# GpSimd's subtractions moved to VectorE, four expert tiles of batch 0 no longer staged, first EMA over 19 slots

### What does this kernel compute?

```python
ctx = causal_ema(x, tau_ctx)                       # h = alpha * h + b_t
wg = sigmoid(concat([x, ctx]) @ Wg.T + bg)
gated = x * wg
mod = 0.5 + sigmoid(gelu(x @ Wn1.T + bn1) @ Wn2.T + bn2)       # 8 columns
traces = [causal_ema(gated * mod[..., d], tau_raws[d]) for d in range(8)]
temporal = einsum('dbtc,dc->btc', traces, softmax(blend, axis=0))
gate = sigmoid(temporal @ Wtemp.T + btemp)
soma = gelu(x @ Wsoma.T + bsoma)
x = x + layernorm((soma * gate) @ Wout.T) * gamma + beta
# five dense networks on the new x, F = 1024
s0, s1, s2 = [relu(x @ share_wi[i]) @ share_wo[i] for i in range(3)]
a, b = type_idx, type_idx + 1                      # type_idx is 0, 1 or 2; four experts
expert_out = wa * relu(x @ expert_wi[a]) @ expert_wo[a] + wb * relu(x @ expert_wi[b]) @ expert_wo[b]
g = softmax(relu(first_token([expert_out, s0, s1, s2]) @ gate_w1) @ gate_w2)
out = x + expert_out * g[0] + s0 * g[1] + s1 * g[2] + s2 * g[3]
```

### Which lines change?

GpSimd computes nothing any more. The weight rests of batch 0, the EMA inputs of the opening, the third part of the gated block's weights and the rest of x of batch 1 are made by VectorE; the addition of 0.5 to mod moves into the EMA input. The two experts that batch 0 uses are stored from wi and wo as they are split, as the shared networks are, so that only the eight tiles of the two other experts pass through ex; their transfers are issued by GpSimd, and they are rounded and subtracted in fixed slots. Batch 0 has plans of its own: one EMA every 2.5 slots from slot 5 instead of every 2 slots from slot 7.5. In the opening the modulation's matmuls stand between the two halves of the gate, and the context's rest stands ahead of the third weight part on VectorE. The fillers of TensorE ahead of x go from 10 to 20, and 14 are new ahead of the temporal gate.

```diff
-TILES = 4 * NE
+TILES = 8
...
 FIRST_PLANS = {
-    "sync": from_slot(PLAN_SYNC, 8, {4: ["mod"], 5: ["modb0", "modb1"]}),
-    "tensor": from_slot(PLAN_TENSOR, 8, {3.5: ["mod"], 4.5: ["wgate"]}),
-    "scalar": from_slot(PLAN_SCALAR, 8, {0.5: ["x_hi"], 1.5: ["ctx_hi"], 4: ["mod"], 5: ["wgate"]}),
-    "vector": from_slot(PLAN_VECTOR, 7.5, {0.5: ["ctx_scan", "mod_hidden_lo", "x_lo"], 2: ["ctx_lo"],
-                                           6: ["gated"]}),
+    "sync": {**from_slot(PLAN_SYNC, 8, {1: ["mod"], 1.5: ["modb0", "modb1"]}), 34.5: ["next_x"]},
+    "tensor": {0.5: ["mod"], 3.5: ["wgate"], 27: ["tgate"], 30: ["out"], 33.5: ["turn"]},
+    "scalar": {0: ["x_hi"], 0.5: ["mod"], 1.5: ["ctx_hi"], 4: ["wgate"], 25.5: ["temp_hi"], 27.5: ["tgate"], 28.5: ["sg_hi"],
+               31: ["ln_sqrt"], 34.5: ["turn"], 35.5: ["x2_hi"], 37: ["next_x_hi"], 39.5: ["next_ctx_hi"]},
+    "vector": {0: ["mod_hidden_lo"], 0.5: ["ctx_scan", "x_lo"], 2: ["ctx_lo"], 4.5: ["gated"],
+               25.5: ["temp_lo"], 28: ["sg"], 28.5: ["sg_lo"], 30.5: ["ln_stats"], 31.5: ["ln_norm"], 35: ["x2"], 36: ["x2_lo"],
+               37.5: ["next_x_lo"], 38: ["next_ctx_scan"], 39.5: ["next_ctx_lo"]},
     "gpsimd": {},
 }
-
-
-FILLERS = {"x": 10, "out": 3, "normed1": 2, "x2": 7, "gate": 5, "mix": 20}
+for _d in range(D):
+    FIRST_PLANS["vector"][5 + 2.5 * _d] = [f"ema_in{_d}"]
+    FIRST_PLANS["vector"][6 + 2.5 * _d] = [f"ema_out{_d}"]
+
+
+FILLERS = {"x": 20, "temp": 14, "out": 3, "normed1": 2, "x2": 7, "gate": 5, "mix": 20}
 OPEN_SPREAD = 2
-OPEN_VECTOR_INPUTS = {0: 0, 1: 1, 4: 3, 6: 5}
+TILE_ROUNDS = {20: 2, 21: 3, 31: 4, 32: 5, 42: 6, 43: 7}
+TILE_RESTS = {2: 0, 3: 1, 26: 2, 27: 3, 33: 4, 34: 5, 44: 6, 45: 7}
 GATE_PART_SLOT = 31
...
+            def kept_place(split, u):
+                ffn, half = u // 2, u % 2
+                if ffn < NS:
+                    return split[ffn, half]
+                return split[bass.ds(expert["now"] + ffn, 1), half].rearrange("o p f -> (o p) f")
+
             def keep_wi(u):
 
                 sp.wait_ge(wi_ready, u + 1)
-                sp.dma_start(split_wi[u // 2, u % 2], f32(wi[:, u % 2, :, :]).rearrange("p s f -> p (s f)"))\
+                sp.dma_start(kept_place(split_wi, u), f32(wi[:, u % 2, :, :]).rearrange("p s f -> p (s f)"))\
                     .then_inc(wi_kept[u % 2], 16)
 
             def keep_wo(u):
 
                 sp.wait_ge(wo_ready, u + 1)
-                sp.dma_start(split_wo[u // 2, u % 2], f32(wo[:, u % 2, :, :]).rearrange("p s f -> p (s f)"))\
...
-                    if b == 1:
-                        sp.wait_ge(kept[u % 2], 16 * (u // 2 + 1))
+                    if b == 1 and u < 2:
+                        sp.wait_ge(kept[u], 16 * (UNITS // 2))
...
-                    if k % 4 == 1 and m + 1 < 2 * NS:
-                        keep_wi(m + 1)
-                    if k % 4 == 3 and m + 1 < 2 * NS:
+                    if k % 4 == 3 and m + 1 < UNITS:
                         keep_wo(m + 1)
                 if k % 4 == 0 and not (last and m + 1 >= UNITS) and unit_of(b, m + 1)[0] > 0:
                     load_wo(b, m + 1)
                 if k % 4 == 2 and not (last and m + 2 >= UNITS) and unit_of(b, m + 2)[0] > 0:
                     load_wi(b, m + 2)
-                if (j := tile_at(b, k, 5)) is not None:
-                    load_tile(j)
-                if (j := tile_at(b, k, 9)) is not None:
-                    keep_tile(j)
...
-                pe.wait_ge(modh_split, 1)
-                modulation(ps_up[1][:, :]).then_inc(open_mod, 1)
...
                 for m in range(CT):
+                    if m == 1:
+                        pe.wait_ge(modh_split, 1)
+                        modulation(ps_up[1][:, :]).then_inc(open_mod, 1)
...
-                act.wait_ge(open_mod, 1)
-                act.activation(mod[:, :], ps_up[1][0:D, :], ACT.Sigmoid, bias=par[0:D, C_BN2:C_BN2 + 1])\
-                    .then_inc(open_modded, 1)
-
-                act.wait_ge(open_modded, 1)
-                act.activation(mod[:, :], mod[:, :], ACT.Copy, bias=0.5).then_inc(mod_ready, 1)
...
+                for c in range(CT):
+                    if c == 1:
+                        act.wait_ge(open_mod, 1)
+                        act.activation(mod[:, :], ps_up[1][0:D, :], ACT.Sigmoid, bias=par[0:D, C_BN2:C_BN2 + 1])\
+                            .then_inc(mod_ready, 1)
                     act.wait_ge(open_wgate, c + 1)
...
+                for j in range(2):
+                    tile_round(j)
...
+            def wi_rest(u):
+                dve.wait_ge(wi_hi_ready, u + 1)
+                lo(wi_lo[:, u % 2, :], raw_wi[:, u % 2, :], wi_hi[:, u % 2, :]).then_inc(wi_ready, 1)
+
+            def wo_rest(u):
+                dve.wait_ge(wo_hi_ready, u + 1)
+                lo(wo_lo[:, u % 2, :], raw_wo[:, u % 2, :], wo_hi[:, u % 2, :]).then_inc(wo_ready, 1)
+
+            def tile_rest(j):
+                dve.wait_ge(ex_hi_ready, j + 1)
+                lo(ex[:, j % 2, 1, :].bitcast(F32R), ex[:, j % 2, 1, :], ex[:, j % 2, 0, :]).then_inc(ex_lo_ready, 1)
...
+                if b == 0 and k % 4 == 1 and (k + 3) // 4 < UNITS:
+                    wo_rest((k + 3) // 4)
+                if b == 0 and k % 4 == 3 and (k + 5) // 4 < UNITS:
+                    wi_rest((k + 5) // 4)
+                if b * SLOTS + k in TILE_RESTS:
+                    tile_rest(TILE_RESTS[b * SLOTS + k])
+                if b == 0 and k == 30:
+                    expert_weights()
+                if k == (30 if b == 0 else 0):
...
-                    dve.tensor_tensor(open_traces[d % len(open_traces)][:, c, :], modulation, gates[:, c, :], ALU.mult)\
-                        .then_inc(open_in_dve, 1)
+                    dve.scalar_tensor_tensor(open_traces[d % len(open_traces)][:, c, :], modulation, 0.5, gates[:, c, :],
+                                             ALU.add, ALU.mult).then_inc(open_in_dve, 1)
...
+                dve.wait_ge(ctx_hi_ready, 1)
+                lo(both(ct_lo), both(ctxt), both(ct_hi)).then_inc(ctx_split, 1)
+                dve.wait_ge(modh_hi_ready, 1)
+                lo(modh_lo[:, :], modh[:, :], modh_hi[:, :]).then_inc(modh_split, 1)
                 dve.wait_ge(wc_loaded[2], 16)
                 dve.tensor_copy(wc_hi[:, W_PARTS[2]], raw_wc[:, W_PARTS[2]]).then_inc(wc_hi_last, 1)
-                dve.wait_ge(ctx_hi_ready, 1)
-                lo(both(ct_lo), both(ctxt), both(ct_hi)).then_inc(ctx_split, 1)
+                dve.wait_ge(wc_hi_last, 1)
+                lo(wc_lo[:, W_PARTS[2]], raw_wc[:, W_PARTS[2]], wc_hi[:, W_PARTS[2]]).then_inc(wc_ready[2], 1)
                 dve.wait_ge(ident_loaded, 16)
                 for d in range(OPEN_SPREAD):
                     dve.tensor_scalar(select[:, d, :], ones[0:D, :], ident[0:D, d:d + 1], None, ALU.mult)\
                         .then_inc(open_select, 1)
-                dve.wait_ge(modh_hi_ready, 1)
-                lo(modh_lo[:, :], modh[:, :], modh_hi[:, :]).then_inc(modh_split, 1)
                 blend_weights()
-                expert_weights()
...
+                open_input(0)
                 for d in range(D):
-                    for e, place in OPEN_VECTOR_INPUTS.items():
-                        if place == d:
-                            open_input(e)
+                    if d + 1 < D:
+                        open_input(d + 1)
                     open_scan(d)
...
+                dve.wait_ge(open_x1_hi, 1)
+                lo(x2_lo[:, 1, :, :], y[:, 1, :, :], x2_hi[:, 1, :, :]).then_inc(open_x1_split, 1)
...
+                wi_rest(0)
...
+                wo_rest(0)
...
+            wi_rest(1)
...
-            def mixture(b, k, parity, last):
-                m = k // 4
-                if b == 0 and k % 4 == 0 and m + 1 < UNITS:
-                    wo_rest(m + 1)
-                if b == 0 and k % 4 == 2 and m + 2 < UNITS:
-                    wi_rest(m + 2)
-                if (j := tile_at(b, k, 7)) is not None:
-                    tile_rest(j)
-
-            def open_input(d):
-
-
-                if d >= len(open_traces):
-                    pool.wait_ge(open_sum, (d - len(open_traces) + 1) * CT)
-                pool.wait_ge(open_modb[d // 2], 16)
-                for c in range(CT):
-                    pool.tensor_tensor(open_traces[d % len(open_traces)][:, c, :], open_modulation[:, d // 2, d % 2, :],
-                                       gates[:, c, :], ALU.mult).then_inc(open_in_pool, 1)
-
-            def opening():
-                pool.wait_ge(wc_hi_last, 1)
-                pool.tensor_tensor(wc_lo[:, W_PARTS[2]], raw_wc[:, W_PARTS[2]], f32(wc_hi[:, W_PARTS[2]]), ALU.subtract)\
-                    .then_inc(wc_ready[2], 1)
-                pool.wait_ge(gated_ready, CT)
-                for d in range(D):
-                    if d not in OPEN_VECTOR_INPUTS:
-                        open_input(d)
-                wi_rest(0)
-                pool.wait_ge(open_x1_hi, 1)
```

(71 more changed lines are left out.)

### Where does the old version spend its time?

One profiled execution on the slowest core, in us unless ns is written; L12 is line 12 of the kernel. 1 busy time (PEld: TensorE's weight loads), 2 busy tenths in 40 slices (PEclk: granted clock), 3 DMA queues, 4 the chain that ended last, 5 costly groups with the idle time before them and its releaser, 6 DMA issues.

```text
span 1133.9 us, 12353 instructions
## 1 busy us (share of the span) xinstructions
PE 1081.6 (95%) x4706; PEld 863.4 (76%) x4706; DVE 795.3 (70%) x1209; ACT 417.8 (37%) x645; POOL 120.6 (11%) x50
## 2 busy tenths in 40 slices
PE   7599778989899999999999999999999999999998
PEld 5177656868688888888888888888888888888886
DVE  7975997738976499556976589556976589545234
ACT  6255434543234423343234423343234423323221
POOL 2804654512000000000000000000000000000000
PEclk9699989989999999999999999999999999999999
DMA  5048795478845456454655446454645556455550
GB/s 196 28 179 310 292 342 195 184 280 288 313 178 203 150 196 231 149 204 168 223 186 186 168 186 232 157 203 170 223 172 184 183 186 214 159 201 185 205 185 19
DMA packets 37772, 224.30 MB, mean 198 GB/s; under 512 B 4498, under 2 KB 4754, under 8 KB 16082
## 3 DMA queue, kind: packets, MB, share of 16 engines
q1 hardware_dynamic: 37714, 223.52, 54.5%
HBM read 189.82 MB, written 33.69 MB: 197 GB/s over the span
## 4 chain that ended last, share of the span: by engine, by line
PE 80%; DVE 12%; DMA 5%; ACT 1%; issue 1%; SPq 0%; POOL 0%; DVEq 0%; ACTq 0%
PE ps_up L590 12%; PE ps_down L590 11%; PE ps_up L592 11%; PE ps_up L591 11%; PE ps_down L592 11%; PE ps_down L591 11%; PE ps_aux L590 3%; PE ps_aux L592 3%; PE ps_aux L591 3%; DMA split_wi<-ex 2%; DVE trace L1140 2%; DVE trace L1178 2%; DVE temporal L1187 1%; DMA ex<-in_expert_wo 1%; DVE hid_lo L1068 1%
## 5 line engine op out<-in xcount | busy, mean ns | idle before, releaser
L1068 DVE SCALAR_TENSOR_TENSOR hid_lo<-ps_up,hid_hi 128x512 fp32r<-128x512 f32 x320 | 217.6, 683 | 283.3 <-ACT hid_hi L864 281.8
L864 ACT ACTIVATE hid_hi<-ps_up 128x512 fp32r<-128x512 f32 x320 | 191.6, 600 | 480.2 <-PE ps_up L592 479.7
L590 PE MATMUL ps_down<-hid_hi,wo 128*128 128x512 f32 x640 | 256.5, 401 | 17.4 <-DVE hid_lo L1068 13.6
L590 PE MATMUL ps_up<-x_hi,wi 128*128 128x512 f32 (+1 forms) x644 | 257.2, 399 | 2.8 <-DMA wi<-split_wi 2.8
L592 PE MATMUL ps_down<-hid_hi,wo 128*128 128x512 f32 x640 | 254.2, 397 | 0.0
L591 PE MATMUL ps_up<-x_lo,wi 128*128 128x512 f32 (+1 forms) x644 | 252.6, 392 | 0.0
L592 PE MATMUL ps_up<-x_hi,wi 128*128 128x512 f32 (+1 forms) x644 | 252.3, 392 | 0.0
L591 PE MATMUL ps_down<-hid_lo,wo 128*128 128x512 f32 x640 | 250.9, 392 | 0.0
L590 PEld LDWEIGHTS ps_down<-hid_hi,wo 128*128 128x128 f32 x640 | 120.4, 188 | 47.9 <-DVE hid_lo L1068 17.5
L590 PEld LDWEIGHTS ps_up<-x_hi,wi 128*128 128x128 f32 x644 | 121.9, 189 | 30.5 <-DMA wi<-split_wi 3.6
L592 PEld LDWEIGHTS ps_up<-x_hi,wi 128*128 128x128 f32 x644 | 121.9, 189 | 28.5
(11 more groups left out here) (198 smaller groups left out, 988.0 us busy)
## 6 DMA issues: line engine op xcount, KB each, us to landing
wi<-split_wi SPq DMA_DIRECT2D x70, 1024.0 KB, 4.9
wo<-split_wo SPq DMA_DIRECT2D x70, 1024.0 KB, 4.9
modb<-mod_scratch SPq DMA_DIRECT2D x28, 512.0 KB, 4.4
split_wi<-ex SPq DMA_DIRECT2D x8, 1024.0 KB, 8.4
split_wo<-ex SPq DMA_DIRECT2D x8, 1024.0 KB, 9.4
split_wi<-wi SPq DMA_DIRECT2D x6, 1024.0 KB, 8.1
split_wo<-wo SPq DMA_DIRECT2D x6, 1024.0 KB, 9.5
xt<-in_x SPq DMA_DIRECT2D x8, 512.0 KB, 3.7
```

Of the source, the lines that this page charges most:

```text
L590: pe.matmul(ps, w_hi, x_hi, start=start, stop=False)
L864: act.activation(hid_hi[:, k % NU, :], ps_up[k % NU][:, :], ACT.Relu).then_inc(hid_hi_ready, 1)
L1068: dve.scalar_tensor_tensor(hid_lo[:, k % NU, :], ps_up[k % NU][:, :], 0.0, f32(hid_hi[:, k % NU, :]), ALU.max, ALU.subtract).then_inc(hid_ ...
```

### How fast was the old version?

| what | value |
|---|---|
| median of the runs | 1137.7 us |
| the profiled execution's own time | 1135.94 us |
| its span in the trace | 1133.9 us |
| TensorE busy | 1081.6 us, 95% |
| VectorE busy | 795.3 us, 70% |
| ScalarE busy | 417.8 us, 37% |
| GpSimd busy | 120.6 us, 11% (50 instructions) |
| chain of waits by engine | PE 80%, DVE 12%, DMA 5% |
| TensorE busy from 30 to 60 us | 17.94 us, mean granted clock 0.62 |
| TensorE busy from 115 to 175 us | 44.99 us |
| from the first scan of batch 0's EMA beside the slots to its last sum | 113.47 to 175.67 us |
| TensorE waiting for hid_lo from 110 to 182 us | 13.6 us |
| TensorE busy from 400 us to the end | 729.9 of 734 us |

### What was expected?

The prediction took VectorE to bound the first 300 us and TensorE the kernel after 400 us. Opening -13, batch 0 -9 and staging -4 summed to -26 us, giving 1112 us, range 1098 to 1124.

### Faster or slower?

Run time went down by 3.5%.

| kernel | runs | median | range |
|---|---|---|---|
| before | 4 | 1138.32 us | 1136.77 to 1140.05 |
| changed | 4 | 1098.68 us | 1098.17 to 1099.06 |

The ratio is 0.9651 with a 95% interval of 0.9634 to 0.9668: 39.6 us faster by the medians, 37.4 us by the spans of the two traces (1133.9 and 1096.5 us).

The account below looks back on a forecast made before the run.

Parts of the forecast that it names:

- Bound in the first 300 us by VectorE, slowed by GpSimd: First 300 us: VectorE bounds, slowed while GpSimd subtracts; first batch's EMA additions take 1592 ns, undisturbed two-input operations 0.65 us.
- Opening, -13 us: First input to last sum: 39.4 us against 28.5 for VectorE alone, 11 saved; context's rest counted as 2 more.
- Batch 0's EMA, -9 us: EMA slots of batch 0: 18 us lost before; VectorE's 63 us against TensorE's 54 still loses 9, so -9 us.
- Staging, -4 us: Eight tiles fewer: most of TensorE's 3.6 us idle at 235 to 250 us and some near 300 go, -4 us.
- The way to the other side: VectorE's rests between hid_lo may wait for ScalarE's rounding: 17 at 1.8 us, 31 us more, 1143 us; slower: chance 0.04.

### Why was the prediction right, and where its sizes were off?

The main cause of the 39.6 us is that VectorE's operations on two SBUF tensors stood still while GpSimd computed, and GpSimd no longer computes. (SBUF and PSUM are the two memories beside the engines; the matmuls write PSUM. A hid_lo is the rest that VectorE makes once per slot; "hid_lo 10 to 30" is the stretch between the starts of the 10th and the 30th, counted from 0.) With the kernel before left as it was but GpSimd's subtractions beside the slots cut from 1024 to 16 columns, 27.9 us went, and in its trace the EMA stretch of batch 0 (hid_lo 10 to 30) is 21.2 us shorter; with 14 useless subtractions added on GpSimd to the changed kernel, 21.5 us came back, and that stretch, where the change had won 23.2 us, is 21.2 longer. The Trainium skill, SBUF — State Buffer, section "SBUF: two separate sides", says that GpSimd and a VectorE operation with two SBUF inputs take a shared port pair as "an **exclusive lock**, not a bandwidth split". By that rule the trace agrees: EMA additions overlapped by GpSimd took up to 2.89 us instead of 0.67.

Point by point:

- Bound in the first 300 us by VectorE, slowed by GpSimd: right. VectorE was busy 79.1 of 85.4 us in the EMA stretch before.
- Opening, -13 us: right. The rest of batch 0's x2 that starts the slots ended at 78.85 us before and at 64.17 now, -14.7 (VectorE's timelines, before and changed, stand below). The first EMA input came 3.45 us earlier (2 had been counted), the EMA itself took 11.3 less (11), and from the last sum on it takes as long as before, 15.9 us. Of this, 2.7 us are given back by hid_lo 10, in slots where VectorE now carries rests too. The context's rest, which took 4.33 us before, stood beside GpSimd's subtraction of the third weight part (11.79 to 15.32 us), and takes 1.23 now. Of the opening's gain one part alone was tried: with four of the EMA inputs back on GpSimd the changed kernel took 3.5 us more. Another 8.4 us of lengthening are read from the timeline of before, beside four subtractions of 1024 columns; what the new order won by itself is not shown.

```profile
77.38 1.47 DVE L1060 TENSOR_TENSOR x_lo<-x,x_hi 128x512 fp32r<-128x512 f32 x2
```

```profile
62.70 1.47 DVE L1049 TENSOR_TENSOR x_lo<-x,x_hi 128x512 fp32r<-128x512 f32 x2
```

- Batch 0's EMA, -9 us: the mechanism was right and the term too small; this is the step that failed. It said 18 us lost before and 9 still lost after. The 18 came from reading the EMA of before as 113.5 to 175.7 us, 62 us against the 44 us of TensorE's 16 slots. These two times, as in the table of the profile before, are pieces on the chain of waits and not the ends of the EMA: VectorE's timeline has its first input at 109.79 us and the end of its last sum at 181.63, 71.8 us, so that by the same count 28 us were lost. In the changed kernel it ran from 90.17 to 150.36 us, 60.2 us against the 54 of 19.5 slots: 6 lost and not 9. The 3 us between them are those of rounding every piece up: a rest took 1.13 us on the chain, not 1.3, and a hid_lo 0.58 to 0.60 in a row of operations, not 0.65. The marks of hid_lo say the same: between those of slots 10 and 26, 16 slots or 44 us of TensorE, before took 69.4 us and the changed kernel 49.5, 25 lost before and 5 after. Counting the whole stretch with the temporal gate, 23.2 us were won. The spread over 19 slots, which had no term of its own, is worth 4.2 us: with the old spacing put back the kernel took 1102.9 us.

The first input and the last sums of batch 0's EMA on VectorE, before:

```profile
109.79 1.40 DVE L1178 SCALAR_TENSOR_TENSOR temporal<-modb,blend_w,gates 128x512 f32<-128x512 f32 x2
...
180.37 1.26 DVE L1187 TENSOR_TENSOR temporal<-trace,temporal 128x512 f32<-128x512 f32 x2
```

and changed:

```profile
90.17 1.42 DVE L1187 SCALAR_TENSOR_TENSOR temporal<-modb,blend_w,gates 128x512 f32<-128x512 f32 x2
...
149.10 1.26 DVE L1196 TENSOR_TENSOR temporal<-trace,temporal 128x512 f32<-128x512 f32 x2
```

- Staging, -4 us: net -2.9, but by two larger terms. Late in the staging (hid_lo 42 to 58) 9.5 us were won. Halving the tiles alone in the kernel before wins 11.5 there, and cutting GpSimd's subtractions alone wins 8.3: the waits are read as those of a ring of load, rounding, subtraction and store that was too slow for its slots, and that either remedy makes fast enough. In the chain before a tile's store of 9.01 us, from 273.96 us on, and a load of 7.92 us follow one another ahead of ScalarE's next ReLU at 291.90 us. VectorE's operations there were lengthened too, two inputs of batch 1's EMA to 2.48 and 1.93 us instead of 0.74. Which of the two remedies did it in the changed kernel can't be told apart, since it does both.
- Not foreseen: 6.6 us given back between hid_lo 30 and 42, where the changed kernel idles 5.5 us. The waits show two causes, TensorE for ScalarE's read-out (2.7 us), with the rounding of a tile (1.04 us) just ahead of it on ScalarE, and TensorE for VectorE's sum of the experts (2.6 us), which stood behind the rest of the next x, whose transfer was 6.63 us on its way. That is read from the chain and was not tried.

TensorE's waits in that stretch, and the chain:

```profile
PE ps_down L577 <- ACT y L865: 2.7, 1, 2.7
PE ps_down L577 <- DVE y L1077: 2.6, 1, 2.6
```

```profile
176.35 1.04 ACT ex L822
177.39 0.59 ACT y L865
...
190.05 6.63 DMA xt<-in_x
...
198.97 1.13 DVE xg_lo L1049
...
204.62 0.76 DVE y L1077
```

- The way to the other side, that each rest on VectorE would wait for ScalarE's rounding: it did not happen. None of VectorE's 20 rests of wi and wo had idle time before it.

The sum was 26 us and 39.6 came, inside the range by 0.7 us; with the EMA's term off by 14 us, it was the width of the range that held it. The traces hold 37.4 of the 39.6: 12.0 up to hid_lo 10 (13 forecast), 23.2 in the EMA stretch (9), 2.9 in the staging and what was given back (4), and 0.7 lost later. So what was missing lies in the EMA stretch, 14 us, and the other terms were 3 us too large. The other 2.2 us can't be placed; two kernels with the opening of before reached their first hid_lo 2.2 and 2.5 us later than the trace of before did, which would be as much.

### What carries over to other kernels?

Where VectorE is the bottleneck of a stretch, GpSimd is not a free second engine for work on SBUF tensors: giving it 17 subtractions (21 us of VectorE's own time) made this kernel 10.9 us slower. Look for VectorE groups whose mean is above that of the same shape elsewhere in the trace, and price GpSimd's work at what it does to them; a stretch where VectorE reads PSUM, or idles, is the place for it. And time lost between two engines is best sized from marks read off the engine's own timeline: the chain of waits shows only the pieces that lie on it, and here it hid 10 of the EMA's 72 us. The same pair of marks in both kernels (here the starts of hid_lo 10 and 30) also holds what the clock costs: in that stretch it was 0.92 before and is 1.00 now.

### What did the runs show of the hardware?

In the kernel before, only VectorE's operations with two SBUF tensors were lengthened. There 22 of the 320 hid_lo, which read one tensor from PSUM and one from SBUF, overlapped GpSimd's work and took 0.679 us on the mean, against 0.683 of the others; four bn_stats out of PSUM took 0.423 against 0.423. Eight overlapped additions of two SBUF tensors took 2.29 us on the mean against 0.67, and seven overlapped scans 1.88 against 1.21. In the run with the 17 weight rests back on GpSimd one operation of another kind was lengthened as well, a comparison of 128x8 numbers in SBUF with a constant: 2.29 us against 0.16, beside a subtraction from 183.28 to 185.67 us.

The lengthening is the remainder of GpSimd's operation, not a share of speed. In the kernel before, every lengthened addition and input of the EMA beside the slots ended 0.55 us after GpSimd's operation, and every lengthened scan 1.08 us after it, whether they had begun 0.24 or 2.0 us behind its start; those that had begun before GpSimd kept their usual 0.67 and 1.21 us. It depends on when the two meet, which is why a mean of 14 can hide single ones four times as long.

In the kernel before, twelve of GpSimd's last fifteen subtractions of 128x1024 took 2.35 to 2.43 us, VectorE's take 1.21; beside the EMA, where the two met most, GpSimd's took 2.56 to 3.34. The Trainium skill, GPSIMD Engine Reference, section "4.1 Engine selection", calls it about twice as slow for two inputs; by that rule the trace agrees, at 2.0 times. What it costs VectorE comes on top: the 14 useless subtractions added 21.5 us to the kernel, 1.5 us each.
